# An embedding MLP: three tiles and one at the end, own buffers for the first table's slices, thirteen tiles copied row by row

### Which function is being tuned?

```python
ue = user_emb[user_ids]                      # (2048, 64) from (125000, 64)
ie = item_emb[item_ids]
se = jax.vmap(lambda t, idx: t[idx], in_axes=(0, 1), out_axes=1)(sparse_tables, sparse_features)
concat = jnp.concatenate([ue, ie, se.reshape(2048, -1)], axis=-1)   # (2048, 1792)
h = jax.nn.relu(concat @ W1 + b1)            # W1 (1792, 128)
return jax.nn.sigmoid(h @ W2 + b2)           # W2 (128, 1)
```

### What was edited?

Six things change together.

- **The last jobs.** The last tiles of chunk 10 are one job of three tiles ("few") and one of one tile ("alone"). Only the sum of the last tile is carried over, and VectorE copies it. The job before them is the last four tiles of chunk 9. Heads of the other three groups of tiles are spread over the jobs that are left, one behind each.
- **The first table.** Its seven slices have seven buffers (three of them in space that x[1] and x_kept[1] use later), so that no load waits for a buffer; each comes in one transfer where two were issued. GpSimd clears the tail of the three new buffers first, and its first gather into x[1] waits until all seven slices are split.
- **The first small loads.** The identity and the scan numbers move from SyncE's queue to ScalarE's; b1, W2 and b2 are loaded after the row copies; W1 is loaded two slices later and waited for at the first product.
- **VectorE's first work.** The scan's index arithmetic comes before the mask numbers; the one-hot table is computed behind all the low parts of the first table.
- **Field 21.** Tiles 14 and 15 are scanned, tile 13 is gathered, and thirteen tiles are copied: 992 rows (7.75 tiles) on SyncE's queue and 672 (5.25) on ScalarE's. There are 369 gathers.
- **The plan.** Jobs with copied rows are placed four scans behind the estimate of the copies, where it was two.

The core of the diff:

```diff
-SP_COPIES = [(t, 0, P) for t in (4, 5, 8, 9, 12, 2, 3)]
-ACT_COPIES = [(t, 0, P) for t in (6, 7, 10, 11, 13)]
+SP_COPIES = [(t, 0, P) for t in (0, 1, 4, 5, 8, 9)] + [(12, 0, 96), (10, 0, P)]
+ACT_COPIES = [(t, 0, P) for t in (2, 3, 6, 7)] + [(12, 96, P), (11, 0, P)]
...
-    scan = [(a, t) for a in range(tables) for t in range(tiles if a < tables - 1 else LAST_TILES)]
+    scan = [(a, t) for a in range(tables) for t in range(0 if a < tables - 1 else tiles - LAST_TILES, tiles)]
...
+    last = tiles - TOGETHER
     parts = [(c, q * TOGETHER, TOGETHER) for c in range(chunks) for q in range(quads)]
-    last = parts.index((final, tiles - TOGETHER, TOGETHER))
-    parts[last:last + 1] = [(final, t, 1) for t in range(tiles - TOGETHER, tiles)]
+    parts = [part for part in parts if part[0] < single_chunk and part[:2] not in ((final - 1, last), (final, last))] + \
+        [(final - 1, last, TOGETHER), (final, last, TOGETHER - 1), (final, tiles - 1, 1)] + [part for part in parts if part[0] >= single_chunk]
...
-                    behind = max(behind, 2 + beside * rows_of(copies[:n + 1]) // rows_of(copies))
+                    behind = max(behind, 4 + beside * rows_of(copies[:n + 1]) // rows_of(copies))
...
-    ready.sort(key=lambda r: (r[2][2] == 1, r[1] == len(scan), r[0]))
+    ready.sort(key=lambda r: (r[2][2] < TOGETHER, r[2][2] == 1, r[1] == len(scan), r[0]))
...
+    few, alone = left[-2], left[-1]
+    assert jobs[few] == (final, last, TOGETHER - 1) and jobs[alone] == (final, tiles - 1, 1)
...
-    finish_behind = {j: [q for q in range(quads) if min(max(closes[q] + 1, left[0]), alone[0] - 1) == j] for j in left}
-    finished = [(q * TOGETHER, TOGETHER) for j in left for q in finish_behind[j] if q != last_quad]
-    finished += [(jobs[j][1], 1) for j in alone]
-    assert sum(count for _, count in finished) == tiles
-    assert max(closes) < alone[0] and len(alone) == len(others) + 1
+    closes = [max(j for j in js if j < few) for js in quad_jobs]
+    last_quad = quads - 1
+    finish_behind = {}
+    for q in sorted(range(last_quad), key=lambda q: closes[q]):
+        finish_behind[next(j for j in left if j > closes[q] and j not in finish_behind)] = q
+    ends = closes[:last_quad] + [few, alone]
+    assert closes[last_quad] == few - 1 and max(finish_behind) < few
+    finished = [(finish_behind[j] * TOGETHER, TOGETHER) for j in sorted(finish_behind)] + [jobs[few][1:], jobs[alone][1:]]
...
+        later = x_kept[1][:].rearrange("p t e -> p (t e)")
+        early = [later[:, :cols], later[:, cols:2 * cols], x[1][:].rearrange("p t e -> p (t e)")[:, :cols]]
...
-                return [(0, SPREAD, REACH), (SPREAD, P, REACH)]
+                return [(0, P, REACH)]
...
+        def home_of(i):
+            return i if i < SLICES else i % LOADS
+        def load_to(i):
+            return table[home_of(i)][:] if home_of(i) < LOADS else early[home_of(i) - LOADS]
...
-            sp.dma_start(numbers[:], scan_numbers).then_inc(numbers_loaded, DMA_INC)
-            sp.dma_start(eye[:], ident).then_inc(eye_loaded, DMA_INC)
...
-                if i >= LOADS:
-                    sp.wait_ge(low_ready, 2 * (i - LOADS) + 2)
-                elif i == LOADS - 1:
-                    sp.wait_ge(tail_clear, 1)
+                if i >= SLICES:
+                    sp.wait_ge(low_ready, 2 * before_in_home(i)[-1] + 2)
+                elif i >= LOADS - 1:
+                    sp.wait_ge(tail_clear, i - LOADS + 2)
                 for first, end, rows in load_parts(i):
-                    sp.dma_start(table[i % LOADS][first:end, :rows * emb], table_rows(i, first, end, rows)).then_inc(table_loaded[i % LOADS], DMA_INC)
-                if i == SLICES - 1:
+                    sp.dma_start(load_to(i)[first:end, :rows * emb], table_rows(i, first, end, rows)).then_inc(table_loaded[home_of(i)], DMA_INC)
+                if i == SLICES + 1:
                     sp.dma_start(w1[:], W1.rearrange("(c p) n -> p c n", p=P)).then_inc(w1_loaded, DMA_INC)
-                    sp.dma_start(b1_col[:], b1.rearrange("(p a) -> p a", a=1)).then_inc(head_loaded, DMA_INC)
-                    sp.dma_start(w2_col[:], W2).then_inc(head_loaded, DMA_INC)
-                    sp.dma_start(b2_all[:], b2.rearrange("(a n) -> a n", a=1).broadcast_to([P, 1])).then_inc(head_loaded, DMA_INC)
...
+            sp.dma_start(b1_col[:], b1.rearrange("(p a) -> p a", a=1)).then_inc(head_loaded, DMA_INC)
+            sp.dma_start(w2_col[:], W2).then_inc(head_loaded, DMA_INC)
+            sp.dma_start(b2_all[:], b2.rearrange("(a n) -> a n", a=1).broadcast_to([P, 1])).then_inc(head_loaded, DMA_INC)
...
+            for i in range(LOADS, SLICES):
+                nc.gpsimd.memset(load_to(i)[P - 32:, :], 0.0).then_inc(tail_clear, 1)
...
+                if c == 1 and gathers[n - 1][0] == 0:
+                    pool.wait_ge(half_copied, 2 * SLICES)
...
+            dve.wait_ge(multiplied, few + 1)
+            nc.vector.tensor_copy(sums, h_ps[last_quad][:, (TOGETHER - 1) * P:]).then_inc(sums_moved, 1)
...
+            act.dma_start(eye[:], ident).then_inc(eye_loaded, DMA_INC)
+            act.dma_start(numbers[:], scan_numbers).then_inc(numbers_loaded, DMA_INC)
...
+            act.wait_ge(head_loaded, 3 * DMA_INC)
+            act.wait_ge(copied[SP_COPIES[-1][0]], P * DMA_INC)
             for j in left:
                 move(j)
-                for q in finish_behind[j]:
-                    if q == last_quad:
-                        act.wait_ge(multiplied, closes[q] + 1)
-                        nc.scalar.copy(sums, h_ps[q][:]).then_inc(sums_moved, 1)
-                    else:
-                        relu(closes[q], q * TOGETHER, TOGETHER)
-                if j in alone:
-                    relu(j, jobs[j][1], 1)
+                if j in finish_behind:
+                    q = finish_behind[j]
+                    relu(closes[q], q * TOGETHER, TOGETHER)
+                if j == few:
+                    act.wait_ge(sums_moved, 1)
+                if j in (few, alone):
+                    relu(j, *jobs[j][1:])
...
-            def carry_over(j):
-                at = jobs[j][1] % TOGETHER * P
+            def carry_over():
                 pe.wait_ge(sums_moved, 1)
-                if sum_of(j) is pick_ps[1]:
-                    pe.wait_ge(picked_read, 2 * len(scan))
-                else:
-                    pe.wait_ge(relu_ready, len(others))
-                nc.tensor.matmul(sum_of(j)[:, :P], eye[:], sums[:, at:at + P], start=True, stop=False)
+                pe.wait_ge(picked_read, 2 * len(scan))
+                nc.tensor.matmul(sum_of(alone), eye[:], sums, start=True, stop=False)
...
             for j in left:
-                if j not in alone:
+                if j < few:
                     turn(j)
                     multiply(j - 1)
-                    for q in finish_behind.get(j - 2, []):
-                        if q != last_quad:
-                            head(q * TOGETHER, TOGETHER)
-                else:
-                    if j == alone[0]:
-                        multiply(j - 1)
-                    turn(j)
-                    carry_over(j)
-                    if j == alone[0]:
-                        for i in (j - 2, j - 1):
-                            for q in finish_behind.get(i, []):
-                                if q != last_quad:
-                                    head(q * TOGETHER, TOGETHER)
-                    if j > alone[0]:
-                        head(jobs[j - 1][1], 1)
-                    multiply(j)
-            head(jobs[left[-1]][1], 1)
+                    if j - 2 in finish_behind:
+                        head(finish_behind[j - 2] * TOGETHER, TOGETHER)
+            multiply(few - 1)
+            if few - 2 in finish_behind:
+                head(finish_behind[few - 2] * TOGETHER, TOGETHER)
+            turn(few)
+            if few - 1 in finish_behind:
+                head(finish_behind[few - 1] * TOGETHER, TOGETHER)
+            multiply(few)
+            turn(alone)
+            carry_over()
+            multiply(alone)
+            head(*jobs[few][1:])
+            head(*jobs[alone][1:])
```

More of the change, by code:

```diff
@@ L81, in rec_mlp @@
     sparse_rows = sparse_tables.rearrange("f v e -> (f v) e")
-    scan = [(a, t) for a in range(tables) for t in range(tiles if a < tables - 1 else LAST_TILES)]
+    scan = [(a, t) for a in range(tables) for t in range(0 if a < tables - 1 else tiles - LAST_TILES, tiles)]
     scan_at = {(SCANS[a], t): n for n, (a, t) in enumerate(scan)}
     singles = [(SINGLE_FIELD, t) for _, t in BLOCKS]
-    assert [t for _, t in singles] == list(range(LAST_TILES, LAST_TILES + len(singles)))
+    assert [t for _, t in singles] == list(range(len(singles)))
     split_at = {(a - 1) * tiles + (4 + 2 * k if k < SLICES - 1 else tiles - 1): a * SLICES + k for a in range(1, tables) for k in range(SLICES)}
@@ L155, in rec_mlp @@
             now += GROUP_US
```

(85 more changed lines are left out.)

13 lines of the change are left out of this document (removed).

### What does the profiler show before the change?

The page is one execution under the profiler, slowest core; times in us unless marked ns, Lnnn a source line. Parts: engine busy times, 40 slices in busy tenths (PEclk is TensorE's granted clock), DMA queues, the critical chain, the costliest instruction groups (busy, mean ns, idle before and its releaser), DMA issues.

```text
span 477.7 us, 9393 instructions
## 1 busy us (share of the span) xinstructions
PE 470.3 (98%) x2304; PEld 406.7 (85%) x2304; DVE 302.6 (63%) x354; ACT 103.3 (22%) x176; POOL 350.0 (73%) x375
## 2 busy tenths in 40 slices
PE   7999999999999999999999999999999999999997
PEld 4888888898888888988888899888888898888866
DVE  6887766667565666667456666677566575657520
ACT  4810222222010222122002222203002222124023
POOL 5777777777777777777777777777777777777770
PEclk9999999999999999999999999999999999999996
DMA  7973444444423335345223434343344444433330
GB/s 186 219 190 30 66 66 68 66 67 71 66 28 68 56 40 100 33 68 105 30 28 67 62 33 67 67 68 68 66 29 65 36 60 68 28 30 27 27 26 5
DMA packets 23264, 30.43 MB, mean 64 GB/s; under 512 B 10741, under 2 KB 12813, under 8 KB 23210
## 3 DMA queue, kind: packets, MB, share of 16 engines
q0 software_dynamic: 11840, 12.15, 29.7%
q1 hardware_dynamic: 9778, 17.30, 12.3%
q10 hardware_dynamic: 1592, 0.39, 0.4%
HBM read 29.79 MB, written 0.01 MB: 62 GB/s over the span
## 4 chain that ended last, share of the span: by engine, by line
PE 96%; DVE 2%; ACT 1%; DMA 1%; issue 0%; ACTq 0%; DVEq 0%
PE pick_ps L649 76%; PE h_ps L726 11%; PE xt_ps L705 5%; PE h_ps L649 2%; PE spread_ps L735 1%; PE spread_ps L643 1%; DVE mask L440 1%; DMA field_ids<-n_r_sparse_features_dram 1%; DVE low L431 0%; ACT relu_h L599 0%; ACT xt_ps L585 0%; DVE picked L452 0%; ACT high L574 0%; PE h_ps L717 0%; PE pick_ps L705 0%
## 5 line engine op out<-in xcount | busy, mean ns | idle before, releaser
L393 POOL DMA_INDIRECT x<-L_rec_sparse_tables_dram,field_rows x320 | 302.0, 944 | 97.7 <-issue 96.5
L649 PE MATMUL pick_ps<-high,mask 128*128 128x448 f32 x896 | 331.3, 371 | 1.2 <-DVE picked L452 0.7
L649 PE MATMUL pick_ps<-low,mask 128*128 128x448 f32 x896 | 327.5, 365 | 0.5 <-DVE low L431 0.4
L452 DVE TENSOR_TENSOR picked<-pick_ps,one_hot 128x448 f32<-128x448 f32 x128 | 120.4, 943 | 130.2 <-PE pick_ps L649 130.1
L649 PEld LDWEIGHTS pick_ps<-high,mask 128*128 128x128 f32 x896 | 168.3, 188 | 15.2 <-ACT high L574 1.3
L649 PEld LDWEIGHTS pick_ps<-low,mask 128*128 128x128 f32 x896 | 168.5, 188 | 13.6 <-DVE low L431 1.2
L593 ACT COPY xt<-xt_ps 128x512 f32<-128x512 f32 (+1 forms) x56 | 32.2, 576 | 293.0 <-PE xt_ps L705 165.1
L460 DVE TENSOR_REDUCE x_kept<-picked 128x64 f32<-128x896 f32 x66 | 71.5, 1085 | 2.2
L440 DVE TENSOR_TENSOR mask<-spread_ps,held 128x896 fp32r<-128x896 f32 x65 | 70.1, 1080 | 0.0
L726 PE MATMUL h_ps<-xt,w 128*128 128x512 f32 (+1 forms) x116 | 61.0, 609 | 0.0
L431 DVE TENSOR_TENSOR low<-xt_ps,high 128x448 fp32r<-128x448 f32 x65 | 40.1, 617 | 22.1 <-ACT xt_ps L585 22.1
(11 more groups left out here) (56 smaller groups left out, 82.6 us busy)
## 6 DMA issues: line engine op xcount, KB each, us to landing
x_kept<-L_rec_sparse_tables_dram SPq DMA_DIRECT2D x896, 0.2 KB
table<-L_rec_sparse_tables_dram SPq DMA_DIRECT2D x28, 448.0 KB
x_kept<-L_rec_sparse_tables_dram ACTq DMA_DIRECT2D x640, 0.2 KB
x<-L_rec_sparse_tables_dram,field_rows POOLq DMA_INDIRECT x320, 3.3
table<-L_rec_sparse_tables_dram SPq DMA_DIRECT2D x7, 392.0 KB
w<-in_L_rec_W_dram SPq DMA_DIRECT2D x1, 896.0 KB, 8.9
x_kept<-L_rec_sparse_tables_dram,field_rows POOLq DMA_INDIRECT x18, 3.4
x<-in_L_rec_user_emb_dram,pair_rows POOLq DMA_INDIRECT x16
```

Of the source, the lines that this page charges most:

```text
L393: nc.gpsimd.indirect_dma_start(out=to, out_offset=None, in_=source, in_offset=bass.IndirectOffsetOnAxis(ap=rows, axis=0), element_offset=o ...
L452: nc.vector.tensor_tensor(picked[n % 2][:, :, s].rearrange("p e s -> p s e"), banks_of(n)[k][:, :half].rearrange("p (s e) -> p s e", e=emb ...
L649: return nc.tensor.matmul(banks_of(n)[b][:, :half], mask[n % MASKS][:, k, :], part[i % PARTS][:, b * half:(b + 1) * half], start=(k == 0 a ...
```

### How fast was the old version?

| | before |
|---|---|
| median time of 3 | 480.26 us |
| the profiled execution: time, span | 479.54 us, 477.7 us |
| TensorE busy (matmul) | 470.3 us, 98% |
| TensorE busy in 44 to 440 us of the span | 396.00 of 396 us |
| GpSimd busy; idle before its gathers, by "issue" | 350.0 us; 0.30 us before each |
| VectorE, ScalarE busy | 302.6 us, 103.3 us |
| granted TensorE clock, 440 to 468, 468 to 472, 472 to 478 us | 1.00, 0.66, 0.50 |
| SyncE's last wait, for the result | 48.2 us |

### What happened to the run time?

New time over old: 1.0044, so close to no change.

The changed kernel takes 482.01 us (median of 20, 480.25 to 484.01) against 479.88 us before (median of 20, 478.80 to 482.25). The ratio is 1.0044, 95% interval 1.0030 to 1.0057: slower by 2.1 us. The profiled execution took 482.76 us with a span of 481.0 us, 3.3 us more than before.

A forecast was written before the change was run, and what follows sets the result against it. TensorE was taken to bound the kernel, so only start and end count: 0.3 us at the start and 4.6 us at the end gain 4.9 us, 480.3 - 4.9 = 475.4 us, between 473.4 and 478.0 us.

The forecast's parts named there:

- The start: Stretch up to the first low part (8.70 us before the change): an earlier table transfer and seven buffers give 0.3 us.
- an earlier table transfer does not move the masks: At the start, two masks occupy VectorE until 8.78 us; loading the table sooner would not shift them.
- The middle: TensorE's 66 scans, without pause from 44 to 440 us: the change leaves them as they are, no gain or loss.
- TensorE bounds the kernel: it never pauses from 44 to 440 us: Premise for the whole kernel: TensorE sets the time, and the change leaves its 66 scans as they are.
- only the start and the end can move the time: Drawn from TensorE never pausing: gains of 0.3 us at the start and 4.6 us at the end, none between.
- The end: Last full product (464.92 us) to last sigmoid (475.50 us): one short round replaces four; sigmoid near 470.9 us, 4.6 us earlier.
- GpSimd's last gather: At the end, started at 464.91 us; one gather fewer brings it to about 463.7 us, rows landing near 466 us.
- 1.0 + 1.6 + 2.3 = 4.9 us: After the last gather's rows: three-tile turn and product 1.0 us, two heads 1.6 us, one short round 2.3 us.
- SyncE's room: SyncE's queue fits 96 further rows: 38 us added one for one, to 466 us, much absorbed by waits between table loads.
- the forecast's slow side: Waits don't absorb SyncE's rows; last copied tiles come at about 466 us or later, giving about 483 us; slower by over 0.3%: 0.05.

### Why was the prediction wrong?

The main cause of the slowdown is the new place of two small loads at the start. The change starts the table slices 0.9 us earlier and puts the identity and the scan numbers on ScalarE's queue, where they are issued while the slices are already in flight, and behind the field ids' 208 KB. The numbers took 7.2 us instead of 2.2 us to land, the identity 5.7 instead of 2.5 us, the field ids 4.2 instead of 2.6 us, and the masks of the first three scans start 3.9 us later. Putting the two loads back ahead of the slices, with all else as changed, gave 479.14 us instead of 482.01 us; moving them alone in the kernel before gave 484.32 us instead of 479.79 us. The second cause, 32 more row copies on ScalarE, is below.

- **The start was forecast as 0.3 us won, and 3.6 us were lost.** The step that failed was "an earlier table transfer does not move the masks". It read the chain of the masks on VectorE alone. A mask needs the ids, the identity and the numbers, and the diff moved all three against the slices in the queues. That the first 448 KB start 0.9 us earlier and 7.5 KB land later for it never came into the sum. The early slices themselves gave about 0.15 us, seen with the two loads put back. The Trainium skill, on its page "DMA: Bandwidth & Descriptors", section "Issuing engines are not separate DMA queues", says that transfers from all issuing engines run on the same 16 DMA engines and interleave; this trace agrees as far as it goes: ScalarE's queue did not shield the numbers (7.2 us), nor the field ids, which kept their place on it and took 4.2 instead of 2.6 us while SyncE's slices were in flight. The section "Queues, rings and completion order" adds that the write that raises the semaphore lands only after every earlier write of that DMA engine, across its queues. That would fit a 7.5 KB load that takes 7.2 us behind slices, but no run here tells it from plain sharing, or from the wait behind the ids in ScalarE's own queue.
- **The middle was forecast as unchanged, and 3.8 us were lost.** The step that failed was "TensorE bounds the kernel: it never pauses from 44 to 440 us", and so "only the start and the end can move the time". It took a stretch without pauses as room. SyncE's 96 further rows were priced, ScalarE's 32 were not. ScalarE issues a row copy in about 0.4 us (16 in 6.50 us), 8 to 24 in a row, and between them it has to split the next table's slices. With 32 rows fewer on ScalarE and 32 more on SyncE, what TensorE's scans lost over the first table went from 2.2 us to nothing. About 1 us at the end of the third table remained whatever the number of rows or the placing of the jobs; there ScalarE issues 24 row copies (10.2 us) just before a split, and with the small loads first and twelve tiles copied it still did so 0.7 us later than the kernel before, for a reason that stays open. The Trainium skill, "DMA: Bandwidth & Descriptors", section "Issuing engines are not separate DMA queues", calls the sequencer's time to start a DMA usually small beside the DMA itself. For a single load this trace agrees (0.5 KB took 0.4 us to issue and 2.6 us to land); but an engine that issues 672 copies pays the small part 672 times, and here that fills it.
- **The end was right in mechanism and nearly in size, the size in part by luck.** Forecast were 4.6 us, measured 4.1 us between the product that spreads the last scan's ids and the last sigmoid (27.56 instead of 31.64 us), and the same with the small loads first, with twelve tiles copied, and with both. One round of carry, product, ReLU and head in place of four, and the clock stayed at full speed to the last product, where before it was granted at 0.66 from 468 us and at 0.50 from 472 us on. The luck is in the starting point. The forecast hung the end on GpSimd's last gather, at 463.7 us with rows near 466 us. It started at 465.01 us, and these gathers take 3.3 us from issue to landing, so the rows were there near 468.3 us. That cost nothing, since TensorE, 7.4 us late, turned the last tile only at 476.16 us. With the small loads first and twelve tiles copied (one gather more) the last gather started at 466.19 us and TensorE did wait for its rows, for 0.36 us, hidden behind VectorE's copy of the carried sum. The stretch behind it was sized well: from the turn of three tiles to the sigmoid 4.6 us (474.26 to 478.85), where 1.0 + 1.6 + 2.3 = 4.9 us were forecast.
- **SyncE's room was judged rightly, and narrowly.** Its copies ended at 450.9 us, 15 us before the end of the last scan, although the table loads' waits gave back only part of the time (they fell from 27.4 to 18.4 us). So the 482.01 us are near the 483 us of the forecast's slow side by chance: that way, copies too late for the last jobs, was not taken. With 32 rows more it was: TensorE waited 1.6 us for the copies and ScalarE 3.1 us until the small loads behind them had landed.
- **The sum.** 3.6 + 3.8 - 4.1 = 3.3 us in the profiled executions, 2.1 us in the medians. With the small loads first and twelve tiles copied the kernel takes 477.47 us, 2.3 us under the kernel before: that is what the new end is worth when the other parts do not take it back, less 1 us at the third table and 1 us behind the sigmoid that I can't explain. The changed kernel's times also spread more, 480.25 to 484.01 us in 20 executions, which no trace here explains.

### What carries over to other kernels?

Issue the small loads that the first instructions need before the first large one, and not behind a larger load in their own queue (here both held, and the runs do not tell them apart). When a diff moves a large transfer earlier, ask which small ones now stand behind it. An engine that computes and also issues many small DMAs is as full as both together; its page shows only the computing (ScalarE 21% busy here), so its room is read from the timeline of its queue. When TensorE never waits in a stage, that says nothing of how near a wait is: look at the idle time of the engines that feed it.

### What was not expected of the hardware?

- A 7.5 KB load took 2.2 us when it was issued ahead of the table slices and 7.2 us when it was issued on another engine's queue, 0.95 us after the first of them and behind 272 KB of other loads on that queue.
- TensorE's clock was at half speed for a stretch between 8 and 12 us, after 2.6 us without a product: the granted clock of that window is 0.59 in the changed kernel (0.50 from 9 to 12 us) and 1.00 with the small loads first. In it the first two products of the first slice took 1.52 us, where they had taken 0.68 us before the change. The column does not catch every such stretch: in the kernel with twelve tiles copied the same pause (2.56 us) is followed by the same slow products (1.74 us for the two), and the window shows 1.00. The window of the changed kernel (columns: us, then busy time and instructions of PE, PEld, DVE, ACT and POOL, granted clock, DMA share, GB/s):

```profile
8.00:12.00 4.00, 4.00 (x10) 2.04 (x11) 2.59 (x4) 0.99 (x2) 3.09 (x4) 0.59 1.04 245
```
